# A gated scan and an fp8 projection on one core: turning the results back on VectorE instead of TensorE, with y eight steps behind the scan

## Chip, cores, metric

One Trainium2 chip, one core. The metric is device time in microseconds (us), the median of several executions.

## What is computed

x is 4 x 2048 x 512 in f32. Each row is normalised to xn. With z = sigmoid(xn Wz^T + bz) and b = z * (xn Wh^T + bh), a recurrence runs along the 2048 positions of each batch row:

```
a_t = 1 - z_t + 1e-8
h_t = a_t * h_(t-1) + b_t
out = x + h + y,   y = bf16(fp8(bf16(xn) / s_in) @ fp8(kernel / s_k) * s_in * s_k) + bias
```

All three weight matrices are 512 x 512. The two gate projections are kept near f32 accuracy by splitting: w = w_hi + w_lo and xn = n_hi + n_lo in f16, and three of the four products are summed.

## The kernel before

The 8192 rows of x are cut into 16 groups of 512 positions; a group has four tiles of 128 positions. A step s is one group and one block of 128 output features (eb = 0 to 3), so there are 64 steps. In a step the features lie on the partitions and the 512 positions on the free axis, so that the recurrence is one scan instruction. All orders are written by hand, one list per engine, with semaphores between them. Groups 0 and 1 are written out, the rest is a loop with four groups in its body.

Work on the tiles runs ahead of the steps: the statistics of tile s+7 and the splitting of tile s+6 are done in step s.

- VectorE (DVE) in step s: the gate b (L789, its input ph from PSUM), tile statistics (L590), add_x of step s-1 (L730), scan (L806), moments (L599), hy = h * unscale + y_biased (L815), then in `prepare` the scaling to fp8 (L669) and n_lo = xn - n_hi (L658).
- GpSimd (POOL): a from 1-z (L441), then in `scale_of_tile` four tiny instructions in a chain, var_eps (L404), a power for rstd (L407), mean_rstd (L409), shift (L413), and a copy of the last column of h into h_last (L450), which the scan four steps on starts from.
- ScalarE (ACT): z (L543), xn = x * rstd + shift (L468), 1-z (L551), n_hi (L478), n_bf (L481), y_bf from PSUM (L564), y_biased (L568), n_q (L489).
- TensorE (PE): 8 + 4 matmuls of 512 columns for pz (L844, L845, L851), the same for ph, four transposes of 128 x 128 f32 of hy of step s-1 into po (L881, `turn_back`), and four matmuls for py (L856). pz and py have one buffer each, ph and po two.
- SyncE (SP) issues every large transfer in order: loads of x groups, three transposing DMAs for each group (x_hi, x_lo, x_q) and one store of 1 MB.

x stays in a ring of four groups until add_x has read it; add_x (`out_sb = x + po`) reads po from PSUM and x from SBUF. At the start the weights are scaled and split: row sums on ACT, scaling by DVE in `scale_w` (L608), turning on PE, w_hi on ACT, w_lo on DVE (L616), and the fp8 rounding of the kernel on DVE and POOL (`kernel_power`, `round_kernel`, L419 to L425). The last step is done in two halves of 256 positions.

Of the kernel before, what the change touches and what calls it, by code (L numbers as in the profile page):

```python
# [15 lines left out]
AX_X = mybir.AxisListType.X  # L26
# [3 lines left out]
P = 128  # L30
# [9 lines left out]
WARM_UP = 18  # L40
SAFE_S_IN_SQUARED = 2.0 ** -6


def later(value):

    return not isinstance(value, int) or value > 0


def gated_scan_kernel(nc, x_in, wz_in, bz_in, wh_in, bh_in, kern_in, s_in_in, s_k_in, bias_in, out):
# [18 lines left out]

    with ExitStack() as ctx:
# [19 lines left out]
        minus_half = sb("minus_half", [P, 1], F32)  # L91
        unused = sb("unused", [P, 1], F32)
# [19 lines left out]
        kv = sb("kv", [P, EB, KB, P], F32)  # L112
        km = sb("km", [P, EB, KB, P], F32)
# [8 lines left out]
        rstd = sb("rstd", [P, 4], F32)  # L122
        mean_rstd = sb("mean_rstd", [P, 4], F32)
        shift = sb("shift", [P, 4], F32)
# [5 lines left out]
        n_bf = sb("n_bf", [P, 2, D], BF16)  # L130
# [9 lines left out]
        h = sb("h", [P, 2, GT], F32)  # L140
        h_last = sb("h_last", [P, B, EB], F32)
# [3 lines left out]
        out_sb = sb("out_sb", [P, 2, TT, E], F32)  # L145

        pz = ps("pz", [P, TT, P], F32)
        ph = ps("ph", [P, 2, TT, P], F32)
        py = ps("py", [P, TT, P], F32)
        po = ps("po", [P, 2, TT, P], F32)  # L150
        pw = ps("pw", [P, 2, KB, P], F32)


        x_loaded = [sem(f"x_loaded{i}") for i in range(XR)]
        tile_loaded = [sem(f"tile{i}_loaded") for i in range(TT + 1)]
# [3 lines left out]
        rows_loaded = sem("rows_loaded")  # L159
# [6 lines left out]
        last_stored = [sem(f"last_stored{i}") for i in range(EB + 1)]  # L166
# [4 lines left out]
        row_sums_ready = sem("row_sums_ready")  # L171
        w_scaled = sem("w_scaled")
# [3 lines left out]
        bias_row_ready = sem("bias_row_ready")  # L176
        cols_turned = sem("cols_turned")
# [8 lines left out]
        sp_waited = sem("sp_waited")  # L186
        pool_waited = sem("pool_waited")
        dve_waited = sem("dve_waited")
        act_waited = sem("act_waited")
# [4 lines left out]
        shift_ready = sem("shift_ready")  # L194
        xn_ready = sem("xn_ready")
        n_bf_ready = sem("n_bf_ready")
        n_lo_ready = sem("n_lo_ready")
        n_bf_used = sem("n_bf_used")
# [11 lines left out]
        h_last_ready = sem("h_last_ready")  # L210
# [18 lines left out]

        HEAD = 2
        ROUNDS = (G - HEAD) // B

        def all_groups(eng, group):
            for g in range(HEAD):
                group(g, g % B, g // B)
            with eng.Fori(0, ROUNDS) as c:
                for j in range(HEAD, HEAD + B):  # L240
                    group(c * B + j, j % B, c + j // B)
            for g in range(HEAD + ROUNDS * B, G):
                group(g, g % B, g // B)

        def there(n, end):

            return not isinstance(n, int) or n < end

        def tiles_at(g, r, q, eb, ahead, first):


            s = g * EB + eb
            if isinstance(s, int) and s < len(first):
                return [(TT + t, t % TT, (TT + t) // TT % B, (TT + t) // TT // B) for t in first[s]]
            if not there(s + ahead, TILES):
                return []
            after = (eb + ahead) // TT
            return [(s + ahead, (eb + ahead) % TT, (r + after) % B, q + (r + after) // B)]

        def tiles_before(g, r, q, eb, ahead, first):

            if eb:
                return tiles_at(g, r, q, eb - 1, ahead, first)
            if r:
                return tiles_at(g - 1, r - 1, q, EB - 1, ahead, first)
            return tiles_at(g - 1, B - 1, q - 1, EB - 1, ahead, first)

        HALVES = [slice(0, TT // 2), slice(TT // 2, TT)]  # L270

        def is_last(s):
            return isinstance(s, int) and s == STEPS - 1

        def x_rows(r, q):
            return x_in[r, bass.ds(q * GT, GT), :].rearrange("(t p) d -> p t d", p=P)

        def out_rows(r, q):
            return out[r, bass.ds(q * GT, GT), :].rearrange("(t p) d -> p t d", p=P)
# [4 lines left out]
        def _(sp):  # L284
            w_dram = [w.rearrange("(b p) d -> p b d", p=P) for w in (wz_in, wh_in)]

            def load_tile(t):
                sp.dma_start(x[:, t // TT, t % TT], x_in[t // TT, t % TT * P:(t % TT + 1) * P, :]).then_inc(
                    tile_loaded[t], 16)

            def load_w(eb):
                for w in range(2):
                    sp.dma_start(wnat[:, w, eb], w_dram[w][:, eb]).then_inc(w_loaded[w][eb], 16)
# [5 lines left out]
            load_tile(3)  # L299
            sp.dma_start(kern[:], kern_in.rearrange("(k p) e -> p k e", p=P)).then_inc(kern_loaded, 16)  # L300
            load_w(1)
            sp.dma_start(gate_rows[0:EB], bz_in.rearrange("(b p) -> b p", p=P)).then_inc(rows_loaded, 16)
            sp.dma_start(gate_rows[EB:2 * EB], bh_in.rearrange("(b p) -> b p", p=P)).then_inc(rows_loaded, 16)
            sp.dma_start(bias_row16[:], bias_in.rearrange("(b p) -> b p", p=P)).then_inc(rows_loaded, 16)
            load_tile(TT)
            load_w(2)

            def turn_group(g, i):  # L310

                sp.wait_ge(n_bf_ready, g * TT + TT)
                sp.sem_inc(sp_waited, 1)
                if later(g * EB - EB):
                    sp.wait_ge(ph_done, g * EB - EB)
                sp.sem_inc(sp_waited, 1)
                sp.dma_start_transpose(x_hi[:, i].rearrange("p t k c -> p (t k) c"), flat(n_hi[:, i])).then_inc(hi_turned[i], 16)
                sp.wait_ge(n_lo_ready, g * TT + TT)
                sp.sem_inc(sp_waited, 1)
                sp.dma_start_transpose(x_lo[:, i].rearrange("p t k c -> p (t k) c"), flat(n_lo[:, i])).then_inc(lo_turned[i], 16)  # L320
                sp.wait_ge(n_q_cast, g * TT + TT)
                sp.sem_inc(sp_waited, 1)
                sp.wait_ge(n_q_settled, g * TT + TT)
                sp.sem_inc(sp_waited, 1)
                if later(g * EB - EB):
                    sp.wait_ge(py_done, g * EB - EB)
                sp.sem_inc(sp_waited, 1)
                sp.dma_start_transpose(x_q[:, i].rearrange("p t k c -> p (t k) c"), flat(n_q[:, i])).then_inc(q_turned[i], 16)

            def store(g, r, q):  # L330

                sp.wait_ge(out_ready, g * EB + EB)
                sp.sem_inc(sp_waited, 1)
                sp.dma_start(out_rows(r, q), out_sb[:, r % 2]).then_inc(stored[r % 2], 16)


            pair = TT // 2
            sp.wait_ge(n_bf_ready, pair)
            sp.dma_start_transpose(x_hi[:, 0, 0:pair].rearrange("p t k c -> p (t k) c"), flat(n_hi[:, 0, 0:pair])).then_inc(first_hi_turned, 16)
            sp.wait_ge(n_lo_ready, pair)  # L340
            sp.dma_start_transpose(x_lo[:, 0, 0:pair].rearrange("p t k c -> p (t k) c"), flat(n_lo[:, 0, 0:pair])).then_inc(first_lo_turned, 16)
            sp.wait_ge(n_bf_ready, TT)
            sp.dma_start_transpose(x_hi[:, 0, pair:TT].rearrange("p t k c -> p (t k) c"), flat(n_hi[:, 0, pair:TT])).then_inc(hi_turned[0], 16)
            sp.dma_start(x[:, 1, 1:TT], x_rows(1, 0)[:, 1:TT]).then_inc(x_loaded[1], 16)
            sp.wait_ge(n_lo_ready, TT)
            sp.dma_start_transpose(x_lo[:, 0, pair:TT].rearrange("p t k c -> p (t k) c"), flat(n_lo[:, 0, pair:TT])).then_inc(lo_turned[0], 16)
            sp.wait_ge(n_q_cast, TT)
            sp.wait_ge(n_q_settled, TT)
            sp.dma_start_transpose(x_q[:, 0].rearrange("p t k c -> p (t k) c"), flat(n_q[:, 0])).then_inc(q_turned[0], 16)
# [617 lines left out]
```

## Time and profile before

| | |
|---|---|
| median of 3 runs | 462.22 us (462.12 to 462.39) |
| the profiled execution | 462.34 us, its span 460.3 us |
| PE busy | 428.9 us, 93% of the span |
| DVE busy | 345.4 us, 75% |
| ACT busy | 331.1 us, 72% |
| POOL busy | 172.1 us, 37% |
| DMA moved | 61.73 MB |

The span runs from the first to the last instruction; 2.0 us of the profiled execution lie around it. Busy PE is not PE at its peak, since its matmuls overlap; the distance from one start to the next is what a matmul costs. The same holds on DVE and ACT, where an instruction that waits for nothing starts some 0.08 us before the one ahead of it is booked as ended.

### The profile page before, as it was taken

The numbers are of one execution on the slowest core, as the hardware profiler recorded it, in microseconds if no ns is written. First come the engines' busy times: TensorE is split into PE (matmuls) and PEld (weight loads), VectorE is DVE, ScalarE is ACT, GpSimd is POOL, SyncE is SP. The second block draws the span as 40 slices with busy tenths as digits, with TensorE's granted clock in tenths as the row PEclk, the third lists the DMA queues.
The fourth block names the chain that finished last, engine by engine and source line by source line (L and its number), as shares of the span: only waits on it lengthen the run. The fifth ranks groups of instructions, "written<-read, shape, count | busy, mean of one in ns | idle before, by whom it ended". The sixth has DMA issues, their size and how long they took to land.

```text
span 460.3 us, 8024 instructions
## 1 busy us (share of the span) xinstructions
PE 428.9 (93%) x2112; PEld 214.0 (46%) x2112; DVE 345.4 (75%) x572; ACT 331.1 (72%) x542; POOL 172.1 (37%) x407
## 2 busy tenths in 40 slices
PE   0788689889999999999999999999999999999995
PEld 0543245334445445544544454444445445444543
DVE  4899977868777887778777877778777877776545
ACT  5978457877776777768776777768786787766443
POOL 4477625343243433433243433433243433431110
PEclk9999999999999999999999999999999999999999
DMA  7790251485575472745565472745565472724322
GB/s 251 186 294 2 46 117 67 80 240 101 132 180 141 138 181 96 143 177 97 139 172 141 135 184 92 143 177 95 138 172 143 133 182 96 138 93 93 78 82 70
DMA packets 120493, 61.73 MB, mean 134 GB/s; under 512 B 100992, under 2 KB 103560, under 8 KB 120456
## 3 DMA queue, kind: packets, MB, share of 16 engines
q1 hardware_dynamic: 120168, 61.36, 52.0%
q14 instruction: 28, 0.23, 0.1%
q8 instruction: 9, 0.15, 0.1%
q10 hardware_dynamic: 288, 0.00, 0.0%
HBM read 19.40 MB, written 16.78 MB: 79 GB/s over the span
## 4 chain that ended last, share of the span: by engine, by line
PE 78%; ACT 3%; issue 2%; DMA 2%; DVE 2%; POOL 1%; ACTq 0%; DVEq 0%; POOLq 0%; SPq 0%
PE pz L851 11%; PE py L856 11%; PE pz L844 10%; PE pz L845 10%; PE ph L851 10%; PE ph L844 10%; PE ph L845 10%; PE po L881 5%; DMA x_lo<-n_lo 1%; DMA x_q<-n_q 1%; ACT n_hi L478 1%; ACT n_bf L481 1%; POOL rstd L407 1%; ACT y_bf L564 1%; ACT n_q L489 0%
## 5 line engine op out<-in xcount | busy, mean ns | idle before, releaser
L789 DVE SCALAR_TENSOR_TENSOR b<-ph,bh_scaled,z 128x512 f32<-128x512 f32 x63 | 47.2, 749 | 88.2 <-PE ph L851 68.8
L844 PE MATMUL pz<-x_hi,w_hi 128*128 128x512 f16 x256 | 97.3, 380 | 3.1 <-DVE w_lo L616 3.1
L844 PE MATMUL ph<-x_hi,w_hi 128*128 128x512 f16 (+1 forms) x260 | 98.1, 378 | 0.0
L845 PE MATMUL ph<-x_hi,w_lo 128*128 128x512 f16 (+1 forms) x260 | 97.9, 378 | 0.0
L845 PE MATMUL pz<-x_hi,w_lo 128*128 128x512 f16 x256 | 97.5, 381 | 0.0
L543 ACT ACTIVATE z<-pz,cols,unscale 128x512 f32<-128x512 f32 x64 | 49.5, 774 | 54.7 <-PE pz L851 54.4
L806 DVE TENSOR_TENSOR_SCAN h<-a,h_last,b 128x512 f32<-128x512 f32 x63 | 80.5, 1278 | 3.9 <-POOL a L441 3.7
L468 ACT ACTIVATE xn<-x_ring,shift,rstd 128x512 f32<-128x512 f32 x64 | 51.9, 811 | 42.2 <-POOL shift L413 42.1
L441 POOL TENSOR_SCALAR a<-one_minus_z 128x512 f32<-128x512 f32 x64 | 39.9, 624 | 110.2 <-ACT one_minus_z L551 109.8
L404 POOL TENSOR_SCALAR var_eps<-moments 128x1 f32<-128x1 f32 x64 | 32.4, 507 | 125.9 <-DVE moments L599 124.4
L856 PE MATMUL py<-x_q,kq 128*128 128x512 bf16 x256 | 65.7, 379 | 2.2 <-DMA x_q<-n_q 2.2
L851 PE MATMUL pz<-x_lo,w_hi 128*128 128x512 f16 x256 | 65.7, 379 | 1.4 <-DMA x_lo<-n_lo 1.4
L851 PE MATMUL ph<-x_lo,w_hi 128*128 128x512 f16 (+1 forms) x260 | 65.9, 376 | 0.0
L564 ACT ACTIVATE y_bf<-py,s_product 128x512 bf16<-128x512 f32 x64 | 43.2, 675 | 17.6 <-PE py L856 17.6
L815 DVE SCALAR_TENSOR_TENSOR hy<-h,unscale,y_biased 128x512 f32<-128x512 f32 x63 | 47.4, 752 | 7.5 <-issue 3.8
L590 DVE BATCH_NORM_STATS2 stats<-x_ring 128x6 f32<-128x512 f32 x64 | 43.7, 683 | 5.8 <-DMA x_ring<-in_L_attn_x_dram 5.8
L568 ACT ACTIVATE y_biased<-y_bf,cols 128x512 bf16<-128x512 bf16 x64 | 46.2, 722 | 2.1
L407 POOL TENSOR_TENSOR rstd<-var_eps,minus_half 128x1 f32<-128x1 f32 x64 | 43.7, 682 | 5.3
L658 DVE TENSOR_TENSOR n_lo<-xn,n_hi 128x512 f16<-128x512 f32 x64 | 44.6, 697 | 0.3 <-issue 0.3
L881 PE MATMUL po<-ident,hy 128*128 128x128 f32 x252 | 38.1, 274 | 6.1 <-DVE hy L815 6.1
L730 DVE TENSOR_TENSOR out_sb<-x_ring,po 128x512 f32<-128x512 f32 x63 | 42.3, 671 | 0.8 <-PE po L881 0.8
L844 PEld LDWEIGHTS pz<-x_hi,w_hi 128*128 128x128 f16 x256 | 25.1, 98 | 34.5 <-DVE w_lo L616 2.5
(69 smaller groups left out, 506.2 us busy)
## 6 DMA issues: line engine op xcount, KB each, us to landing
out_dram<-out_sb SPq DMA_DIRECT2D x15, 1024.0 KB, 4.3
x_ring<-in_L_attn_x_dram SPq DMA_DIRECT2D x14, 1024.0 KB, 5.9
x_ring<-in_L_attn_x_dram SPq DMA_DIRECT2D x5, 256.0 KB, 5.4
w_natural<-in_L_attn_Wz_dram SPq DMA_DIRECT2D x4, 256.0 KB, 5.4
w_natural<-in_L_attn_Wh_dram SPq DMA_DIRECT2D x4, 256.0 KB, 5.7
x_ring<-in_L_attn_x_dram SPq DMA_DIRECT2D x1, 768.0 KB, 5.2
out_dram<-out_sb SPq DMA_DIRECT2D x3, 256.0 KB, 2.3
kern<-in_L_ffn_kernel_dram SPq DMA_DIRECT2D x1, 512.0 KB, 6.6
```

Of the source, the lines that this page charges most:

```text
L407: nc.gpsimd.tensor_tensor(rstd[:, i:i + 1], var_eps[:, i:i + 1], minus_half[:], ALU.pow).then_inc(rstd_chain, 1)
L468: nc.scalar.activation(xn[:, i], x[:, xslot, i], ACT.Identity, scale=rstd[:, i:i + 1], bias=shift[:, i:i + 1]).then_inc(xn_ready, 1)
L543: nc.scalar.activation(z[:, eb % 2], flat(pz[:]), ACT.Sigmoid, scale=unscale[:, 0, eb:eb + 1], bias=cols[:, eb:eb + 1]).then_inc(z_ready, 1)
L564: nc.scalar.activation(y_bf[:, eb % 2], flat(py[:]), ACT.Copy, scale=s_product[:]).then_inc(y_ready, 1)
L789: v.scalar_tensor_tensor(b[:, eb % 2], flat(ph[:, eb % 2]), bh_scaled[:, eb:eb + 1], z[:, eb % 2], ALU.add, ALU.mult).then_inc(b_ready, 1)
L806: v.tensor_tensor_scan(h[:, eb % 2], a[:, eb % 2], b[:, eb % 2], h_last[:, r, eb:eb + 1], ALU.mult, ALU.add).then_inc(h_ready, 1)
L815: v.scalar_tensor_tensor(hy[:, eb % 2], h[:, eb % 2], unscale[:, 1, eb:eb + 1], y_biased[:, eb % 2], ALU.mult, ALU.add).then_inc(hy_ready, 1)
L844: pe.matmul(dst, w_hi[:, w, kb, cut], x_hi[:, slot, tiles, kb], start=(kb == 0), stop=False)
L845: pe.matmul(dst, w_lo[:, w, kb, cut], x_hi[:, slot, tiles, kb], start=False, stop=False)
L851: last = pe.matmul(dst, w_hi[:, w, kb, cut], x_lo[:, slot, tiles, kb], start=False, stop=(kb == KB - 1))
L856: last = pe.matmul(py[:], kq[:, eb, kb], x_q[:, slot, :, kb], start=(kb == 0), stop=(kb == KB - 1))
L881: last = pe.transpose(po[:, eb % 2, t], hy[:, eb % 2, t * P:(t + 1) * P], ident[:])
```

## The change

The turn from features-on-partitions back to positions-on-partitions leaves TensorE. VectorE transposes each 32 x 32 block of hy (128 x 512 f32) into out_sb, and the block order that is still wrong is put right by the addresses of the stores: 16 blocks of 32 positions, one DMA for each 32 partitions, with pieces of 512 bytes in DRAM. For this the features of one step are every fourth one (weights, biases and kernel are read as "(p b) d" with b = eb), so the transposes write every fourth element. The residual x is loaded a second time in that same layout (x_again), and add_x is then an addition of SBUF to SBUF, both with a step of four elements. x_ring shrinks to three groups, po goes, pz and py get two buffers.

The y projection, hy, the turn and add_x run eight steps behind the scan (LAG), for which ten buffers of h are kept; the scan reads its start straight from them, and the h_last copy goes. Eight extra such units are put at steps 48, 50, 52, 54 and 60 to 63.

Normalising moves: POOL writes xn itself (x - mean) * rstd, 128 x 512, in place of ACT; minus_mean replaces mean_rstd and shift; n_hi on ACT now comes ahead of 1-z. For the first eight tiles POOL also writes n_bf. The first steps are rewritten: POOL scales the weight blocks 1 to 3, step 0 runs on PE in two halves, the first halves of x_hi and x_lo being turned early, and the fp8 kernel is rounded in steps 2 to 10. Everything is unrolled; the loop and the sem_inc instructions that stood behind waits are gone.

```diff
-            v.tensor_tensor(out_sb[:, r % 2, :, cut], x[:, r, :, cut], po[:, eb % 2], ALU.add).then_inc(out_ready, 1)
-            def turn_back(s, eb):
-                for t in range(TT):
-                    last = pe.transpose(po[:, eb % 2, t], hy[:, eb % 2, t * P:(t + 1) * P], ident[:])
+    LAG = 8
+    EXTRA_BACK = (48, 50, 52, 54, 60, 61, 62, 63)
+    def backs(s):
+        done = max(0, s - LAG) + sum(e < s for e in EXTRA_BACK)
+        return range(done, done + (s >= LAG) + (s in EXTRA_BACK))
+        def columns(eb, of, slot, blocks=slice(0, BLOCKS)):
+            return of[:, slot, blocks].rearrange("p j (e b) -> p j e b", b=EB)[:, :, :, eb]
+        def store(g):
+            sp.wait_ge(out_ready, g * EB + EB)
+            for quad in range(QUADS):
+                sp.dma_start(quad_rows(out, g, quad), out_sb[quad_parts(quad), g % 2]).then_inc(stored[g % 2], 16)
...
+            # POOL, normalise(t), in step s for t = s + 7, behind a(s)
+                nc.gpsimd.tensor_scalar(xn[:, i], x_tile(t), minus_mean[:, j:j + 1], rstd[:, j:j + 1],
+                                        ALU.add, ALU.mult).then_inc(xn_ready, 1)
...
+            # VectorE, step s
+                gate(s)
+                for t in to_measure:
+                    tile_stats(t)
+                scan(s)
+                for t in to_measure:
+                    tile_moments(t)
+                for k in backs(s)[:1]:
+                    add_y(k)
+                for t in to_split:
+                    low_part(t)
+                for k in backs(s)[:1]:
+                    turn_back(k)
+                for t in round_at(s):
+                    round_x(t)
+                for k in backs(s)[:1]:
+                    add_x(k)
+                for k in backs(s)[1:]:
+                    add_y(k)
+                    turn_back(k)
+                    add_x(k)
...
+                v.transpose(columns(eb, out_sb, g % 2), in_blocks(hy[:, k % 2])).then_inc(turned_back, 1)
+                v.tensor_tensor(columns(eb, out_sb, g % 2), columns(eb, out_sb, g % 2), columns(eb, x_again, g % 2),
+                                ALU.add).then_inc(out_ready, 1)
...
+            # TensorE, step s
+                if s >= 2:
+                    pe.wait_ge(z_ready, s - 1)
+                project_hi(pz[:, s % 2], 0, eb, g % 2)
+                project_lo(pz[:, s % 2], 0, eb, g % 2).then_inc(pz_done, 1)
+                if s >= 2:
+                    pe.wait_ge(b_ready, s - 1)
+                project_hi(ph[:, s % 2], 1, eb, g % 2)
+                project_lo(ph[:, s % 2], 1, eb, g % 2).then_inc(ph_done, 1)
+                for k in backs(s):
+                    project_y(k)
```

## Rows read from the trace of the kernel before

**Rows 1.** The page: the span, and each engine's busy time, share and instructions.

```profile
span 460.3 us, 8024 instructions
PE 428.9 (93%) x2112; PEld 214.0 (46%) x2112; DVE 345.4 (75%) x572; ACT 331.1 (72%) x542; POOL 172.1 (37%) x407
```

**Rows 2.** The chain that ended last, in order of time: start, us, what.

```profile
103.90 0.86 PE py L856 x4
...
447.34 0.86 PE py L856 x4
```

**Rows 3.** The timeline from 206.98 to 214.91 us: start, duration, engine, line, instruction.

```profile
206.98 0.60 PE L881 MATMUL po<-ident,hy 128*128 128x128 f32 x4
207.18 0.75 DVE L789 SCALAR_TENSOR_TENSOR b<-ph,bh_scaled,z 128x512 f32<-128x512 f32 x1 [1.06 <-PE ph L851]
207.41 1.03 PE L856 MATMUL py<-x_q,kq 128*128 128x512 bf16 x4
207.85 0.68 DVE L590 BATCH_NORM_STATS2 stats<-x_ring 128x6 f32<-128x512 f32 x1
208.25 0.62 POOL L441 TENSOR_SCALAR a<-one_minus_z 128x512 f32<-128x512 f32 x1 [1.53 <-ACT one_minus_z L551]
208.28 0.38 PE L844 MATMUL pz<-x_hi,w_hi 128*128 128x512 f16 x1
208.45 0.67 DVE L730 TENSOR_TENSOR out_sb<-x_ring,po 128x512 f32<-128x512 f32 x1
209.03 1.28 DVE L806 TENSOR_TENSOR_SCAN h<-a,h_last,b 128x512 f32<-128x512 f32 x1
210.23 0.15 DVE L599 BATCH_NORM_AGGREGATE moments<-stats 128x2 f32<-128x6 f32 x1
210.49 0.75 DVE L815 SCALAR_TENSOR_TENSOR hy<-h,unscale,y_biased 128x512 f32<-128x512 f32 x1
210.65 0.64 POOL L404 TENSOR_SCALAR var_eps<-moments 128x1 f32<-128x1 f32 x1 [1.78 <-DVE moments L599]
211.16 0.48 DVE L669 TENSOR_SCALAR n_f<-n_bf,s_inverse 128x512 fp8e4<-128x512 bf16 x1
211.37 0.67 POOL L407 TENSOR_TENSOR rstd<-var_eps,minus_half 128x1 f32<-128x1 f32 x1
211.55 0.69 DVE L658 TENSOR_TENSOR n_lo<-xn,n_hi 128x512 f16<-128x512 f32 x1
212.74 0.81 ACT L468 ACTIVATE xn<-x_ring,shift,rstd 128x512 f32<-128x512 f32 x1 [0.89 <-POOL shift L413]
213.46 0.61 ACT L551 ACTIVATE one_minus_z<-z 128x512 f32<-128x512 f32 x1
214.29 0.62 POOL L441 TENSOR_SCALAR a<-one_minus_z 128x512 f32<-128x512 f32 x1 [1.46 <-ACT one_minus_z L551]
```

**Rows 4.** The timelines of DVE and POOL between 51 and 59 us.

```profile
51.76 1.27 POOL L421 TENSOR_TENSOR kv<-kv,km 128x512 f32<-128x512 f32 x1
...
51.99 1.33 DVE L669 TENSOR_SCALAR n_f<-n_bf,s_inverse 128x512 fp8e4<-128x512 bf16 x1
...
57.69 0.74 POOL L441 TENSOR_SCALAR a<-one_minus_z 128x512 f32<-128x512 f32 x1
57.88 1.10 DVE L658 TENSOR_TENSOR n_lo<-xn,n_hi 128x512 f16<-128x512 f32 x1
```

**Rows 5.** The timeline: PE in step 0, the first gate on DVE, PE at step 8.

```profile
20.29 0.38 PE L844 MATMUL pz<-x_hi,w_hi 128*128 128x512 f16 x1 [2.19 <-DVE w_lo L616]
...
34.13 0.74 DVE L789 SCALAR_TENSOR_TENSOR b<-ph,bh_scaled,z 128x512 f32<-128x512 f32 x1
...
89.07 0.38 PE L844 MATMUL pz<-x_hi,w_hi 128*128 128x512 f16 x1
```

**Rows 6.** The timeline: the last matmuls of ph.

```profile
454.13 0.60 PE L851 MATMUL ph<-x_lo,w_hi 128*128 128x256 f16 x4
```

**Rows 7.** The page's DMA queues: packets, MB, share of 16 engines.

```profile
q1 hardware_dynamic: 120168, 61.36, 52.0%
```

More of the change, by code:

```diff
@@ L228, in flat @@
             return ap.rearrange("p t c -> p (t c)")
[L233 to L268, printed above, removed]
@@ L368, in _ @@
-            all_groups(sp, group)
-            last = G - 1
-            rows = out_rows(last % B, last // B)
-            for eb in range(EB - 1):
-                cut = slice(eb * P, (eb + 1) * P)
-                sp.wait_ge(out_ready, last * EB + eb + 1)
-                sp.dma_start(rows[:, :, cut], out_sb[:, last % 2, :, cut]).then_inc(last_stored[eb], 16)
-            cut = slice((EB - 1) * P, E)
+            load_w(1)
+            load_tile(4)
+            load_tile(5)
+            load_w(2)
@@ new lines, in _ @@
+            load_again(0)
+            load_group(5)
+            turn_hi(3)
+            turn_lo(3)
+            turn_q(1)
+            load_again(1)
+            for g in range(3, 12):
+                load_group(g + 3)
+                store(g - 3)
+                load_again(g - 1)
+                turn_hi(g + 1)
+                turn_lo(g + 1)
+                turn_q(g - 1)
+            load_group(15)
+            store(9)
+            load_again(11)
+            turn_q(11)
+            turn_hi(13)
@@ L377, in _ @@
+            turn_lo(13)
+            store(10)
+            load_again(12)
+            turn_q(12)
+            store(11)
+            load_again(13)
+            turn_hi(14)
+            turn_lo(14)
+            turn_q(13)
+            store(12)
+            load_again(14)
+            turn_hi(15)
+            turn_q(14)
+            turn_lo(15)
+            store(13)
+            load_again(15)
+            turn_q(15)
+            store(14)
             for half, tiles in enumerate(HALVES):
+                blocks = slice(tiles.start * P // BLOCK, tiles.stop * P // BLOCK)
@@ L378, in _ @@
                 sp.wait_ge(out_half_ready, half + 1)
-                sp.dma_start(rows[:, tiles, cut], out_sb[:, last % 2, tiles, cut]).then_inc(
-                    last_stored[EB - 1 + half], 16)
-            sp.wait_ge(stored[0], 16 * (G // 2))
-            sp.wait_ge(stored[1], 16 * (G // 2 - 1))
-            for done in last_stored:
-                sp.wait_ge(done, 16)
+                for quad in range(QUADS):
+                    sp.dma_start(quad_rows(out, G - 1, quad, blocks),
+                                 out_sb[quad_parts(quad), (G - 1) % 2, blocks]).then_inc(last_stored, 16)
@@ L473, in high_parts, with high_part @@
+            def high_part(t):
+                g, i = t // TT, t % TT
                 act.wait_ge(xn_ready, t + 1)
[L474 to L476 removed]
+                if i == 0 and g >= 2:
+                    act.wait_ge(hi_turned[g % 2], g // 2 * 16)
+                    if g == 2:
                         act.wait_ge(first_hi_turned, 16)
[L478 removed]
@@ L840, in project_hi, with warm_up @@
+            def warm_up(n):
+                for _ in range(n):
+                    pe.transpose(pz[:, 1, 0], ident[:], ident[:])
             def project_hi(dst, w, eb, slot, tiles=slice(0, TT)):
```

940 lines of the change are left out of this document (461 added, 479 removed).

## The prediction, made before the changed kernel was run

> **What bounds the kernel now.** I read the page first, then the chain that ended last, then the timeline of one steady stretch, then the two ends. The page puts PE at 93% of the span and DVE at 75% [rows 1]. The chain shows what that means: from 103.90 to 447.34 us it is PE alone, one py group for each step, 53 steps in 343.44 us, so 6.48 us a step [rows 2]. The reader is to see that in this stretch no other engine ends a wait. The timeline splits the 6.48: the four transposes of hy hold PE from 206.98 to 207.41, 0.43 us, and what is left, 6.05 us over 28 matmuls of 512 columns, is 0.216 us a matmul (the py four take 0.87 us, 207.41 to 208.28) [rows 3].
>
> Two other clocks run only just below it. DVE, read from start to start, spends 0.67 on the gate, 0.60 on the statistics, 0.58 on add_x, 1.20 on the scan, 0.67 on hy and 0.39 on the fp8 scaling; I take 0.15 for the moments and 0.61 for n_lo (booked 0.69, less the usual overlap): 4.87 us [rows 3]. And there is a ring from step to step: a, scan, moments, var_eps, power, xn, 1-z, next a. It went round in 6.04 us (208.25 to 214.29) [rows 3]. Taking work off PE therefore uncovers these two at once.
>
> Ahead of the steady stretch PE starts at 20.29, DVE reaches its first gate at 34.13, PE reaches step 8 at 89.07 [rows 5]. Eight steps of 6.48 are 52 us; the other 17 us are stalls in the weight preparation and the first groups.
>
> **PE after the change.** The transposes go. In steps 8 to 63 PE has 56 x 24 matmuls for pz and ph and all 64 x 4 for y: 1600 x 0.216 = 345.6 us. The eight extra y units move inside this sum and change nothing in it. Second buffers of pz and py, and y eight steps late, take away every short wait on ACT. A first step without y costs 24 x 0.216 = 5.18 us.
>
> **DVE after the change.** h_last was POOL's, so DVE loses nothing; it gains the block transpose, T. No row shows one. Below, the cheapest 512-column instruction is the fp8 scaling, 0.39; above, the scan, 1.20, at twice the pace of the others. The nearest is an f32 instruction with one SBUF input, the statistics, 0.60 [rows 3]; I take 0.60. The Trainium skill, page "VectorE: DVE Perf Modes", section "The three transpose paths", puts a bf16 128 x 128 at 311 ns; with one element a cycle for the other 384 columns my estimate from that page would be 0.71 booked, 0.63 from start to start, and the sum would rise by under 2 us. The step is 4.87 + 0.60 = 5.47 us, below PE's 6.05. From step 8 on DVE's whole list is 56 x 1.87 (gate, scan) + 64 x 1.85 (hy, T, add_x) + 49 x 0.75 (statistics, moments) + 50 x 0.61 + 57 x 0.39 = 313 us, 90% of PE's.
>
> **What is not free: POOL's new 128 x 512.** n_lo, whose two inputs both lie in SBUF, took 1.10 in place of 0.69 because a had started 0.19 us ahead of it; the fp8 scaling took 1.33 in place of 0.48 behind kv [rows 4]. One of the two engines stands still until the other is through. In the steady stretch before, a falls on the statistics and add_x, each with one SBUF input, and costs nothing (208.25 to 208.87) [rows 3]. Now xn comes to POOL, at the price of a, 0.62 [rows 3], and add_x becomes one more instruction with two SBUF inputs. xn starts one power behind the moments: var_eps ends with hy, as at 211.29, the power takes 0.67 [rows 3], so xn starts 1.8 to 2.3 us behind the moments. DVE is then at the end of T or in the fp8 scaling, add_x following; both can be held. I charge one full hold, 0.60: 6.07 us a step. a itself falls, by the ring, on the gate and statistics of the next step, where it is free; for hand-overs and partial hits I add 0.13. **The pace of steps 8 to 56 is 6.2 us**, DVE's, between 5.47 (no hold, then PE's 6.05 rules) and 6.67 (two holds).
>
> **The ring after the change.** Mean and shift (0.2 us each with their hand-overs) and ACT's xn (0.81) leave; POOL's xn (0.62 to 0.74) [rows 3, 4] and n_hi ahead of 1-z, which I price like 1-z at 0.61 [rows 3], enter. From a to the moments 1.98 as before; var_eps ends at 2.9; power at 3.65, or 4.05 if n_lo holds it; xn at 4.4 to 4.85; n_hi, 1-z and the hand-over 1.4: 5.8 to 6.3 us. It agrees with 6.2 and does not lower it.
>
> **ACT, SP, DMA.** ACT loses xn and is idle in part of each step already; it is hidden behind PE and DVE, and costs its 0.81 only were its list over 6 us. SP gets nine plain issues for a group instead of two. x_again adds 16.8 MB to the 61.36 MB that took 52% of the engines [rows 7]; at the same rate, 52% x 460 x (1 + 16.8/61.4) is 305 us, 71% of 430. The transposing DMAs have their data in step 4g+1 and are needed in 4g+4, some 12 us; that hides them. If the cover went, each us of lateness would cost 1 us for each of 14 groups.
>
> **The first steps.** Until the first gate DVE has six statistics with moments (5), row scales and two weight blocks (2), four n_lo (2.5), four w_lo (2.6), some twenty tiny ones at 0.15 to 0.2 (3.5) and waits for data of about 3 us: 18 to 20 us behind a start near 5, so gate 0 falls at 24 instead of 34.13 [rows 5]. fp8, kernel powers and hy are out of these steps and weight scaling is POOL's. Steps 1 to 3 cost DVE about 7 us each (0.75 x 2, w_lo 1.3, n_lo 0.6 x 2, small ones 1.2, gate and scan 1.87). In steps 4 to 7 POOL is the slowest: a, one xn with its chain (1.7), two n_bf (1.3) and half a kernel rounding (kv is 1.27 [rows 4], two of these or one and a cast), 5 to 7 us. 24 + 21 + 26 puts the end of step 7 at 71: **PE reaches step 8 at 71 instead of 89.07**, uncertain by 7.
>
> **The sum.** PE at step 8: 71. First gate of step 8: + 5.2. Steps 8 to 56: 49 x 6.2 = 303.8, and four extra units, 2.0 each with their waits, 8: gate 57 at 388, done at 388.8. From there statistics, n_lo and xn are over, DVE has 4 to 6 us a step and PE rules again: 144 matmuls are left (ph of step 59 to the end, nine y units), 31.1 us: 419.9. (PE alone would be there at 71 + 345.6 = 416.6.) Before, the span ended 5.6 us behind the last ph (454.13 + 0.60 = 454.7, span 460.3) [rows 1, 6]; now T and add_x stand in series in each half, about 0.9, and three more DMA issues, 1.3: 7.8. Span 427.7, and 2.0 around it (462.34 less 460.3): **430 us**. The profiled execution, 462.34, stands 0.1 above the median of the runs, which I neglect.
>
> **The rivals.**
> - PE alone rules, the holds fall on instructions that don't mind: 416.6 + 7.8 + 2.0 = 426, with a better start 419. For it: DVE's 313 us against 345.6. Against: the hand count of where xn falls.
> - Two holds a step, 6.67: 49 x 0.47 = 23 more, 453. For it: a has no fixed place once DVE lags.
> - The start gains nothing (POOL's longer list eats it): 18 more, 448.
> - **The other side: the step of four elements is dear.** T, and add_x with it, go at the scan's pace, 1.20 in place of 0.60: DVE's step is 7.4 us, 49 x 1.2 = 59 and some 5 in the extra units more: 494, slower. It decides from a pace of 6.85 on (32 us over 49 steps); T alone at 1.20 gives 6.8 and 462. No row has such a step, so nothing of before speaks against it but the even pace of all f32 instructions. The Trainium skill, page "SBUF — State Buffer", section "Specifications (TRN2)", is for it: 16-byte lines that want two hits each for full bandwidth, and a step of four f32 gives one.
> - The turns of x land late behind the 512-byte pieces: 2 us for each of 14 groups, 458.
>
> **How the numbers follow.** The forecast's case (426 to 442) 0.52; PE alone, under 426, 0.10; two holds 0.13; no gain at the start 0.08; late turns 0.04; dear steps 0.13. The range 418 to 456 leaves out the last, which is nearly all slower, and the edges. A difference of 0.2% is about what a measurement of this kernel can tell from none: faster 0.85, same 0.02, slower 0.13.
>
> **What would show it.** Right: PE at step 8 near 71; a steady step of 6.0 to 6.4 with waits of PE on the gate; T booked near 0.69; DVE over 85% busy; n_lo, fp8 or add_x with some instances 0.4 to 0.6 longer. Wrong: T or add_x at 1.2 in every instance; PE at step 8 past 80; PE waiting on x_hi or x_q in every group.

## The result, and the profile after

The change makes the kernel slower: 513.28 us median (510.68 to 514.86, 4 runs) against 462.2, a ratio of 1.110 (95% interval 1.105 to 1.115). The prediction was 430 us, faster, with a range to 456; it was wrong in sign. The profiled execution, at 514.86 us the longest of the four, has a span of 513.0 us at a mean granted TensorE clock of 0.923 (before: 460.3 us, 0.994).

The page of the changed kernel, first the busy times (to be held against [rows 1]), then the granted clock of PE in 40 slices (tenths), SyncE's DMA queue [rows 7] and the chain's shares:

```profile
span 513.0 us, 6433 instructions
PE 424.0 (83%) x1874; PEld 190.3 (37%) x1874; DVE 418.5 (82%) x633; ACT 277.5 (54%) x470; POOL 256.2 (50%) x359
...
PEclk9977996995999999999989999989989799699995
...
q1 hardware_dynamic: 177776, 78.14, 67.3%
...
DVE 31%; POOL 28%; issue 18%; ACT 14%; PE 4%; DMA 1%; DVEq 1%; POOLq 0%; SPq 0%; ACTq 0%
```

PE was the whole chain between 104 and 447 us [rows 2]; now it is 4% of it. DVE and POOL hand the end to each other. PE lost 238 matmuls and yet is busy nearly as long; more of them ran at the lower clock (some 70 of the 1000 single matmuls of 512 columns on x_hi are booked at about 0.63 us in place of 0.38; before, 8). DVE gained 73 us.

The groups of two lines and what normalising became (line, engine, operation, count, then busy us, mean ns of one, idle before):

```profile
L724 DVE STREAM_TRANSPOSE out_sb<-hy 128x512 f32<-128x512 f32 x63 | 69.7, 1107 | 0.7
L731 DVE TENSOR_TENSOR out_sb<-out_sb,x_again 128x512 f32<-128x512 f32 x63 | 70.8, 1124 | 0.6
L424 POOL TENSOR_SCALAR xn<-x_ring,minus_mean,rstd 128x512 f32<-128x512 f32 x64 | 77.4, 1209 | 7.0
L413 POOL TENSOR_SCALAR var_eps<-moments 128x1 f32<-128x1 f32 x64 | 38.9, 608 | 120.5 <-DVE moments L604 119.9
```

T takes 1.07 to 1.19 us in all 63 instances, add_x 1.06 to 1.18 in 61 of 63 (the other two 1.47 and 2.17). The prediction had both at about 0.69 booked, and priced 1.20 only as a rival.

A steady pair of steps from the timeline, answering to [rows 3] (start, duration, engine, line, instruction; in brackets the idle time before and its releaser):

```profile
248.90 1.50 POOL L424 TENSOR_SCALAR xn<-x_ring,minus_mean,rstd 128x512 f32<-128x512 f32 x1
249.67 0.73 DVE L697 SCALAR_TENSOR_TENSOR b<-ph,bh_scaled,z 128x512 f32<-128x512 f32 x1
...
250.43 0.63 ACT L503 ACTIVATE n_hi<-xn 128x512 f16<-128x512 f32 x1 [4.17 <-POOL xn L424]
250.97 0.61 ACT L569 ACTIVATE one_minus_z<-z 128x512 f32<-128x512 f32 x1
...
251.66 0.62 POOL L464 TENSOR_SCALAR a<-one_minus_z 128x512 f32<-128x512 f32 x1 [1.26 <-ACT one_minus_z L569]
...
252.37 1.28 DVE L711 TENSOR_TENSOR_SCAN w_natural<-a,w_natural,b 128x512 f32<-128x512 f32 x1 [1.36 <-POOL a L464]
...
257.36 0.81 POOL L464 TENSOR_SCALAR a<-one_minus_z 128x512 f32<-128x512 f32 x1 [1.27 <-ACT one_minus_z L569]
257.59 0.75 DVE L697 SCALAR_TENSOR_TENSOR b<-ph,bh_scaled,z 128x512 f32<-128x512 f32 x1
...
260.11 0.72 DVE L716 SCALAR_TENSOR_TENSOR hy<-w_natural,unscale,y_biased 128x512 f32<-128x512 f32 x1
260.27 1.21 POOL L413 TENSOR_SCALAR var_eps<-moments 128x1 f32<-128x1 f32 x1 [2.11 <-DVE moments L604]
260.74 0.69 DVE L651 TENSOR_TENSOR n_lo<-xn,n_hi 128x512 f16<-128x512 f32 x1
261.35 1.09 DVE L724 STREAM_TRANSPOSE out_sb<-hy 128x512 f32<-128x512 f32 x1
...
262.29 0.41 DVE L683 TENSOR_SCALAR n_f<-n_bf,s_inverse 128x512 fp8e4<-128x512 bf16 x1
262.49 1.76 POOL L424 TENSOR_SCALAR xn<-x_ring,minus_mean,rstd 128x512 f32<-128x512 f32 x1
262.61 1.08 DVE L731 TENSOR_TENSOR out_sb<-out_sb,x_again 128x512 f32<-128x512 f32 x1
263.61 0.74 DVE L697 SCALAR_TENSOR_TENSOR b<-ph,bh_scaled,z 128x512 f32<-128x512 f32 x1
...
265.52 0.62 POOL L464 TENSOR_SCALAR a<-one_minus_z 128x512 f32<-128x512 f32 x1 [1.26 <-ACT one_minus_z L569]
```

From gate to gate the second step takes 6.02 us, DVE without a gap: T 0.94 and add_x 1.00 from start to start, where 0.60 and 0.58 had been put. The first takes 7.92. Its xn took 1.50 us instead of 0.77 and ended with the gate; ScalarE does n_hi ahead of 1-z and waited for xn; so 1-z, then a, then the scan were late, and DVE stood 1.36 us. In the second step POOL is held twice, var_eps (0.19 us when it is free, here 1.21) and xn (1.76), while hy, n_lo and add_x keep their times. **The holds do fall, but nearly all on POOL**, and DVE pays one step later through n_hi, 1-z and a. Of the 48 xn from 92.8 to 450 us, 21 take 0.77 us and 26 take 1.37 to 2.34; on DVE seven instances in the same stretch are longer than their kind (four hy, two add_x, one n_f). The ring from a to a takes 5.70 us where xn is free (251.66 to 257.36) and 8.16 where it is held (to 265.52). Of the 2.46 more, var_eps (1.21 for 0.19) and xn (1.76 for 0.77) make 2.0, and 0.8 is the scan, which stands behind DVE's own gate and statistics (258.85); the power, shorter by 0.3, gives some back. The two kinds mostly alternate; the pace from the gate of step 20 (186.21) to that of step 44 (355.91) is 7.07 us.

The gates of DVE split the miss of the span against the prediction's own milestones. Step 8's gate stands at 92.9 (put at 71 + 5.2 = 76.2): 16.7 us. Steps 8 to 48 took 291.4 us, 7.28 a step (put at 6.2): 43.4. Steps 48 to 56 took 66.9 (put at 57.6 with four extra units): 9.3. From the gate of step 56 to the end 61.8 (put at 45.9): 15.9. The sum is 85.3, which is 513.0 less 427.7.

Waits over the whole run, first those of the engines, then those of SyncE's queue (engine and line, the releaser, us in total, times, longest):

```profile
ACT n_hi L503 <- POOL xn L424: 164.4, 56, 6.6
...
DVE w_natural L711 <- POOL a L464: 39.2, 23, 4.6
...
PE pz L858 <- DMA x_hi<-n_hi: 29.6, 10, 10.1
...
DVE h_first L711 <- POOL a L464: 13.7, 8, 2.7
...
DVE b L697 <- PE ph L864: 8.3, 5, 2.3
```

```profile
SPq L321 <- DVE out_sb L731: 150.3, 15, 13.8
SPq L291 <- ACT n_hi L503: 47.0, 13, 25.2
SPq L282 <- POOL n_bf L429: 26.9, 2, 21.4
```

The scan waits 52.9 us for a in all. SyncE waits once for 21.4 us, in the load of an x group that needs POOL's n_bf, and the turns of the next group stand behind it in the queue. That is part of why PE reaches step 8 at 85.49 and not at 71:

```profile
85.49 0.61 PE L858 MATMUL pz<-x_hi,w_hi 128*128 128x512 f16 x1 [10.12 <-DMA x_hi<-n_hi]
85.89 0.63 PE L859 MATMUL pz<-x_hi,w_lo 128*128 128x512 f16 x1
```

### The profile page after: what moved, and what is told of

Its sections match the earlier page's. It is cut to its first block, busy times and chain, and to the rows that moved or that the text cites. A ratio compares the mean times of both kernels' runs of the same rounds, so it can differ in the third digit from the quotient of the medians.

```text
span 513.0 us, 6433 instructions
## 1 busy us (share of the span) xinstructions
PE 424.0 (83%) x1874; PEld 190.3 (37%) x1874; DVE 418.5 (82%) x633; ACT 277.5 (54%) x470; POOL 256.2 (50%) x359
## 4 chain that ended last, share of the span: by engine, by line
DVE 31%; POOL 28%; issue 18%; ACT 14%; PE 4%; DMA 1%; DVEq 1%; POOLq 0%; SPq 0%; ACTq 0%
POOL xn L424 10%; DVE out_sb L724 7%; POOL var_eps L413 6%; DVE out_sb L731 6%; DVE hy L716 5%; POOL rstd L418 4%; DVE b L697 4%; ACT y_biased L532 3%; DVE w_natural L711 3%; ACT one_minus_z L569 3%; ACT y_bf L526 2%; ACT n_q L516 2%; ACT n_bf L509 2%; POOL minus_mean L415 2%; POOL n_bf L429 1%
## 5 line engine op out<-in xcount | busy, mean ns | idle before, releaser
L858 PE MATMUL pz<-x_hi,w_hi 128*128 128x512 f16 (+1 forms) x260 | 105.0, 404 | 30.3 <-DMA x_hi<-n_hi 29.6
L503 ACT ACTIVATE n_hi<-xn 128x512 f16<-128x512 f32 x64 | 40.1, 629 | 164.4 <-POOL xn L424 164.4
L859 PE MATMUL pz<-x_hi,w_lo 128*128 128x512 f16 (+1 forms) x260 | 104.9, 404 | 0.0
L413 POOL TENSOR_SCALAR var_eps<-moments 128x1 f32<-128x1 f32 x64 | 38.9, 608 | 120.5 <-DVE moments L604 119.9
L464 POOL TENSOR_SCALAR a<-one_minus_z 128x512 f32<-128x512 f32 x64 | 47.4, 741 | 99.2 <-ACT one_minus_z L569 98.3
L424 POOL TENSOR_SCALAR xn<-x_ring,minus_mean,rstd 128x512 f32<-128x512 f32 x64 | 77.4, 1209 | 7.0
L731 DVE TENSOR_TENSOR out_sb<-out_sb,x_again 128x512 f32<-128x512 f32 x63 | 70.8, 1124 | 0.6
L864 PE MATMUL pz<-x_lo,w_hi 128*128 128x512 f16 (+1 forms) x260 | 69.5, 392 | 1.9 <-DMA x_lo<-n_lo 1.9
L724 DVE STREAM_TRANSPOSE out_sb<-hy 128x512 f32<-128x512 f32 x63 | 69.7, 1107 | 0.7
L711 DVE TENSOR_TENSOR_SCAN w_natural<-a,w_natural,b 128x512 f32<-128x512 f32 x27 | 34.5, 1279 | 23.9 <-POOL a L464 23.3
L532 ACT ACTIVATE y_biased<-y_bf,cols 128x512 bf16<-128x512 bf16 x64 | 46.2, 722 | 3.4 <-DVE hy L716 1.4
(69 smaller groups left out, 506.5 us busy)
```

Source lines behind the costliest of these rows:

```text
L413: nc.gpsimd.tensor_scalar(var_eps[:, i:i + 1], moments[:, i, 1:2], XN_SCALE ** -2, EPS * XN_SCALE ** -2, ALU.mult, ALU.add).then_inc(rstd_ ...
L424: nc.gpsimd.tensor_scalar(xn[:, i], x_tile(t), minus_mean[:, j:j + 1], rstd[:, j:j + 1], ALU.add, ALU.mult).then_inc(xn_ready, 1)
L532: nc.scalar.activation(y_biased[:, k % 2], y_bf[:, k % 2], ACT.Identity, bias=cols[:, 2 * EB + k % EB:2 * EB + k % EB + 1]).then_inc(y_bia ...
L724: v.transpose(columns(eb, out_sb, g % 2), in_blocks(hy[:, k % 2])).then_inc(turned_back, 1)
L731: v.tensor_tensor(columns(eb, out_sb, g % 2), columns(eb, out_sb, g % 2), columns(eb, x_again, g % 2), ALU.add).then_inc(out_ready, 1)
L858: pe.matmul(dst, w_hi[:, w, kb, cut], x_hi[:, slot, tiles, kb], start=(kb == 0), stop=False)
```

## The experiments

Times are single runs unless an interval is given; a kernel before on the same chip took 462.4 to 463.0. "Pace" is the mean from gate 20 to gate 44, 24 steps, read from the timeline. The four runs of the changed kernel lie between 510.7 and 514.9 us, so a difference of some 4 us between single runs is not clear of that spread. In the diffs waits and .then_inc are left out and lines are joined.

**The step of four elements.**

```diff
# t_dense
-                v.transpose(columns(eb, out_sb, g % 2), in_blocks(hy[:, k % 2]))
+                v.transpose(in_blocks(turned[:, k % 2]), in_blocks(hy[:, k % 2]))
-                v.tensor_tensor(columns(eb, out_sb, g % 2), columns(eb, out_sb, g % 2), columns(eb, x_again, g % 2), ALU.add)
+                v.tensor_tensor(columns(eb, out_sb, g % 2), in_blocks(turned[:, k % 2]), columns(eb, x_again, g % 2), ALU.add)
# runs32, in columns()
-            return of[:, slot, blocks].rearrange("p j (e b) -> p j e b", b=EB)[:, :, :, eb]
+            return of[:, slot, blocks].rearrange("p j (b e) -> p j b e", b=EB)[:, :, eb]
```

> The block transpose writes a dense buffer of its own; only add_x still takes the step of four, reading x_again and writing out_sb. If the step of four is what makes the transpose cost 1.107 us, it falls to about 0.69 booked, DVE loses 64 x 0.4 = 26 us and the time falls to 485 to 490. If the transpose of f32 costs 1.1 wherever it writes, nothing moves (511 to 515). add_x stays at 1.12 if the write or the read of x_again decides, and falls only if it was the read of out_sb.

> Only the address pattern of the four feature blocks in out_sb and x_again changes, from every fourth element to runs of 32 neighbours, for the transpose and for add_x; the features land in other columns of the output. If the step of four is the cost, both instructions fall from 1.11 to about 0.69, DVE loses 64 x 0.8 = 51 us and the time falls to 455 to 465. If an f32 transpose is dear in itself, only add_x falls and the time is 480 to 490. If POOL's ring sets the pace, both fall and the time stays above 490.

t_dense took 497.0 us, runs32 475.4. The same four groups in runs32, whose features therefore come out in other columns:

```profile
L724 DVE STREAM_TRANSPOSE out_sb<-hy 128x512 f32<-128x512 f32 x63 | 44.4, 705 | 0.7
L731 DVE TENSOR_TENSOR out_sb<-out_sb,x_again 128x512 f32<-128x512 f32 x63 | 44.0, 698 | 0.6
...
L424 POOL TENSOR_SCALAR xn<-x_ring,minus_mean,rstd 128x512 f32<-128x512 f32 x64 | 67.7, 1058 | 7.0
L413 POOL TENSOR_SCALAR var_eps<-moments 128x1 f32<-128x1 f32 x64 | 21.2, 331 | 106.1 <-DVE moments L604 105.5
```

Same data, same instructions, other access pattern: 1107 to 705 ns and 1124 to 698 ns, 52 us of DVE booked, 38 us of time; 475.4 is still 10 above the 455 to 465 expected. The 38 do not all come off DVE's list: GpSimd's var_eps and xn, both in the ring, fall too (608 to 331 and 1209 to 1058 ns, 27 us in all), as less is held. The runs don't part the two ways. t_dense expected 485 to 490 and gave 497: T fell to 706 ns but add_x stayed at 1112, though one of its inputs was dense. So I asked which operand matters. write4 steps by four only in the result, read4 only in x_again:

> T writes a dense buffer, add_x reads it and x_again in runs (so it adds x of other columns) and writes out_sb in steps of four elements. If the write in steps of four is dear: add_x stays at 1.1 us and the time at 495-499. If the read is: add_x 0.70 us, time 472-478.

> T writes a dense buffer, add_x reads it, reads x_again in steps of four and writes out_sb in runs of 32 (so the columns of the output are other ones). If the read in steps of four is dear: add_x 1.1 us, time 495-499. If the write is: 0.70 us, 472-478. If both are dear by themselves, both kernels show 1.1.

add_x took 1108 ns in write4 and 1098 in read4: **one operand in steps of four is enough, be it read or written, and a second or third adds nothing.** The times were 488.6 and 497.9. DVE's instruction times are the same, but var_eps averages 472 ns in write4 and 589 in read4, 7.5 us over its 64 instances and in the ring, so less is held in write4; why, and whether that is all of the 9 us, stays open.

**Normalising on POOL.** xn_on_act gives it back to ScalarE; z_first leaves it and only puts n_hi behind 1-z.

```diff
# xn_on_act: POOL computes the shift, ScalarE writes xn
-                nc.gpsimd.tensor_scalar(xn[:, i], x_tile(t), minus_mean[:, j:j + 1], rstd[:, j:j + 1], ALU.add, ALU.mult)
+                nc.gpsimd.tensor_tensor(shift[:, j:j + 1], minus_mean[:, j:j + 1], rstd[:, j:j + 1], ALU.mult)
+                nc.scalar.activation(xn[:, t % 4], x_tile(t), ACT.Identity, scale=rstd[:, j:j + 1], bias=shift[:, j:j + 1])
```

> xn goes back to ScalarE (0.81 us there) and POOL computes a shift (0.2 us) in place of the 128 x 512. If the holds between xn on POOL and VectorE's instructions with two SBUF inputs cost time, the alternating 0.77 and 1.8 us go, and with them some 0.5 us a step on average: 480 to 495. If DVE's list alone sets the pace, it stays at 508 to 515.

> ScalarE computes 1-z ahead of n_hi in every step, so that a no longer waits for xn by way of n_hi; POOL's own order (xn of the last step, then a) stays. If the ring from step to step sets the pace, it gets 0.5 to 1 us shorter a step and the time falls by 20 to 40 us, to 475 to 495. If DVE's list sets it, nothing moves beyond 5 us.

xn_on_act: 496.4 us, pace 6.68, just outside its 480 to 495. z_first: 506.5, pace 6.85, although xn was held longer there (mean 1463 ns); that is 6.8 us gained where 20 to 40, or under 5, had been expected. So, as far as one run tells, the way from a late xn to the scan over n_hi and 1-z is real, but it is only part of it; moving the 128 x 512 from POOL to ScalarE gives 16.8 us, with var_eps still held (mean 569 ns), so it isn't the price of all holds. The sum of DVE's list alone (6.0 us a step) doesn't explain 7.07.

**The order of SyncE.** hi_first issues turn_hi and turn_lo of group g+1 ahead of store(g-3) and load_again(g-1).

> In the steady groups SyncE issues the turns of x_hi and x_lo for the next group ahead of the four stores and the four second loads, not behind them; nothing else is changed. Theory that the turn's place in SyncE's list costs time: TensorE's 29.6 us of waits for x_hi fall under 10 us and the time from 513 to 490-500. Rival that VectorE's list sets the pace and the waits for x_hi only fill time that TensorE has over: the waits go, the time stays within 5 us (508-515). Second rival, that the second load, now later, holds add_x at each group's start: 515-530.

519.7 us, 6.4 slower. The waits for x_hi halve (14.8 us), and those for x_q grow from 4.8 us to 32.1:

```profile
PE py L876 <- DMA x_q<-n_q: 32.1, 12, 5.3
```

In the changed kernel the stores start about a step before the turn's data is there (243.75 against 251.09 in one group). Put behind the turns, they and the second loads come ahead of the turn of x_q, which is now late. This other order is no better. What PE's waits for x_hi cost in the change it doesn't show, since they didn't go.

**The first steps.** bf_on_act sets POOL_BF to 0. start does this:

```diff
# start: on DVE behind row_scale, with scale_w gone from POOL
+                for w in range(2):
+                    v.tensor_scalar(wnat[:, eb, w], wnat[:, eb, w], row_inv[:, w, eb:eb + 1], W_TOP, ALU.mult, ALU.mult)
...
# and on ScalarE, sum_rows(0, s + 2) and sum_rows(1, s + 2) ahead of high_part
```

> ScalarE writes n_bf of the first eight tiles, as it does for all later ones; GpSimd loses eight instructions of 128 x 512 and SyncE its wait of 21 us for them. If GpSimd's list is what makes the first eight steps slow: TensorE reaches step 8 at 78-81 instead of 85.5 and the time is 505-509. If the rows' sums and the weight blocks chain the steps (12 us for each of steps 0 to 2): step 8 at 84-86, time 510-514.

> VectorE scales weight blocks 1 to 3 right behind their row scales, in place of GpSimd behind its a and n_bf, and ScalarE takes the row sums of block s+2 ahead of the n_hi of that step. If the chain row sum, row scale, weight scaling, turn, split sets steps 0 to 2: they take 7-9 us each instead of 12, TensorE reaches step 8 at 72-77, time 500-505. If the inputs' arrival or x sets them: under 3 us of change.

bf_on_act: 510.3 us, gate of step 8 at 87.8 instead of 92.9. PE began step 8 at 73.3 instead of 85.5 and then waited for other things. start: 508.6, gate of step 3 at 48.4 instead of 54.7. The 5.1 us that bf_on_act had at step 8 became 3.0 at the end, which is smaller than the spread of the changed kernel's runs; start had 4.7 at step 8 (gate at 88.1) and kept it. Both ended above what their theory asked, 505 to 509 and 500 to 505.

**All together.** The step of four can be had away with the features in the reference's order if partition 32q + c of step eb holds feature 128q + 32eb + c. The first try, quads_all, combined everything, hi_first too:

```diff
# quads: runs32 and
-            w_dram = [w.rearrange("(p b) d -> p b d", b=EB) for w in (wz_in, wh_in)]
+            w_dram = [w.rearrange("(q b c) d -> b q c d", b=EB, c=BLOCK) for w in (wz_in, wh_in)]
-                mine = kern[:].rearrange("p k (c b) -> p k c b", b=EB)[:, :, :, eb]
+                mine = kern[:].rearrange("p k (q b c) -> p k b q c", b=EB, c=BLOCK)[:, :, eb]
```

> All edits together: the turned features lie in runs of 32 (feature 128q + 32eb + c on partition 32q + c, weights and biases loaded for that), ScalarE normalises x, ScalarE writes all n_bf, VectorE scales the weight blocks, row sums early, turns of x_hi and x_lo ahead of stores and second loads. If the causes (step of four about 38 us, held xn 10-17, first steps 10, late turns 10) are separate and add up: 440-450 us. If they overlap, because one engine's list rules after the first of them is mended: 455-468.

518.2 us, a miss of 50 and more; two things in it stand out. The biases were loaded as twelve columns of single elements, and ScalarE could issue nothing else:

```profile
1.65 3.56 ACTq L479 DMA_DIRECT2D cols<-in_L_attn_bz_dram  x4
5.24 12.36 ACTq L481 DMA_DIRECT2D cols<-in_L_attn_bh_dram  x4
17.63 9.12 ACTq L483 DMA_DIRECT2D bias<-in_L_ffn_bias_dram  x4
26.78 1.28 ACT L486 ACT_TABLE_LOAD   x1 [26.78 <-issue]
```

And it had hi_first in it: at each change of group one step took 10 to 13 us from gate to gate, the others 6. The two were taken out together, so neither has a price of its own. With the biases loaded as rows and turned on TensorE, and SyncE's order as in the change, a square of four (lead runs the statistics one tile further ahead from step 8 on):

> Runs of 32 elements in the reference's feature order (biases loaded as rows and turned on TensorE), n_bf of the first tiles by ScalarE, weight blocks scaled on VectorE, row sums early; the turns stand where the change has them. Sum of the single runs: runs of 32 475.4, less 3.0 (n_bf) and 4.7 (weights): 466-470. If part of them was hidden behind VectorE's dear list and shows now: under 464; if TensorE's waits for x_hi now rule: 470-476.

> As q_start, and ScalarE normalises x in place of GpSimd, so that no 128 x 512 of GpSimd but a is left in the steady steps. In the step-of-four kernel this gave 16.8 us. If that came from holds behind add_x of 1.1 us, half is gone with runs of 32 (xn 1.06 us there in place of 1.21): 456-462. If the pace is now that of TensorE and of x_hi: within 3 us of q_start.

> As q_start, and from step 8 on statistics, xn, n_hi and n_lo run one tile (one step) further ahead. In runs of 32, TensorE waited 20.7 us for x_hi because it is ready two steps ahead of VectorE's step. If those waits set the pace: they fall under 8 us and the time is 8-14 us under q_start. If VectorE's list sets it: within 3 us of q_start.

> Both. If holds and late turns are separate causes: 445-452. If ScalarE's list (xn back on it, 5.8 us a step) rules then: 458-464.

477.1, 460.9, 477.6 and 462.3 us: the first 7 above its 466 to 470, the last 10 above its 445 to 452. The lead does nothing, not even to the waits for x_hi (15.0 and 14.6 us without xn on ScalarE, 10.8 and 11.1 with it), of which 8 to 9 us are one wait ahead of the first step. So it doesn't show what those waits cost. xn on ScalarE is worth 16.2 us with runs of 32 as well, not half of it. q_act_start is level with the kernel before (463.0 on that chip), but starts 11 us late (PE's first pz at 26.3; 14.8 in the change). Three runs settle the rest:

```diff
# q_pieces: a weight block in four loads; Wh of block 0 on ScalarE's queue, first turns ahead of load_w(2)
-                    sp.dma_start(wnat[:, eb, w], w_dram[w][eb])
+                    for q in range(QUADS):
+                        sp.dma_start(wnat[quad_parts(q), eb, w], w_dram[w][eb, q])
```

> The changed kernel with ScalarE normalising x, n_bf by ScalarE, weight blocks scaled on VectorE and row sums early; the step of four stays. If causes add up, 513 less 16.8 and some 7: 487-491, and the step of four then accounts for all above 450-461. If the step of four only cost time because GpSimd's holds fell on add_x: under 475.

> The same with runs of 32 elements, weights and biases loaded as in the changed kernel (so the features come out in other columns). q_act_start took 460.9 with TensorE at step 8 only at 86.7; with the contiguous loads step 8 is at 77-80 and every steady step takes 6.04 on TensorE: 450-453. If the late start was made good later: 458-461.

> q_act_start (all in the reference's order) with each weight block loaded in four pieces of 32 partitions, Wh of block 0 on ScalarE's queue, and the bias rows turned between the halves of step 0. If the one load of shape 4 x 32 x 512 per block is what made the start late: TensorE's first matmul of pz at 16-18 instead of 26.3, step 8 at 78-81, time 451-455, 2% faster than before. If more issues on SyncE eat it: 458-463, same as before.

act_start, with xn, n_bf, weights and row sums changed and the step of four kept: 486.8 us, pace 6.83. runs_act_start, the same with runs of 32 (columns as in runs32): 448.6, pace 6.10. The difference is 38.2 us; alone, in runs32, it was 37.9. **q_pieces, 448.0 us (447.35 to 451.6, 6 runs) against 462.4, ratio 0.970 (0.968 to 0.973), computes the whole reference and is faster than both kernels.** It had been expected at 451 to 455. It and q_act_start differ in four things at once (loads in pieces, the queue, the order of the first turns, the place where the biases are turned), so the 13 us are theirs together. Its page:

```profile
span 446.2 us, 6578 instructions
...
PE 404.0 (91%) x1876; PEld 187.3 (42%) x1876; DVE 377.9 (85%) x640; ACT 335.7 (75%) x542; POOL 160.9 (36%) x345
```

Stretches of q_pieces (from:to, us, then busy time and count of PE, PEld, DVE, ACT and POOL, granted clock, DMA share, GB/s):

```profile
88.00:280.00 192.00, 183.44 (x838) 82.38 (x836) 171.67 (x278) 154.44 (x244) 72.34 (x158) 0.97 0.89 191
280.00:330.00 50.00, 50.00 (x233) 22.66 (x232) 45.22 (x75) 41.39 (x68) 17.20 (x40) 1.00 0.90 190
330.00:446.00 116.00, 99.33 (x462) 45.16 (x460) 99.20 (x153) 78.08 (x124) 26.30 (x52) 0.96 0.81 159
```

One stretch of the kernel before:

```profile
186.00:356.00 170.00, 170.00 (x840) 84.11 (x839) 128.98 (x209) 128.31 (x208) 62.38 (x160) 1.00 0.57 144
```

The same stretch of the changed kernel, and its end:

```profile
186.00:356.00 170.00, 151.70 (x677) 64.76 (x676) 148.28 (x219) 100.40 (x171) 89.35 (x121) 0.98 0.75 167
...
451.00:513.00 62.00, 46.15 (x225) 21.73 (x223) 54.19 (x67) 31.58 (x49) 8.77 (x13) 0.92 0.61 136
```

In q_pieces PE has no gap from 280 to 330 us; there the step is PE's, as the prediction wanted for its rival "PE alone". In the stretch shown of the changed kernel PE stands 18 of 170 us.

## Why the prediction was wrong

**What bounds before, and PE's sum: right.** 6.05 us a step without the transposes; PE starts its steps 6.04 us apart in q_pieces, once DVE and POOL let it.

**The price of T and add_x: the step that failed.** "I take 0.60" for T and 0.58 kept for add_x were sized from rows of dense instructions, and the text itself said that no row has such a step. Measured in the changed kernel 0.94 and 1.00 from start to start, 0.76 a step more. The rival "the step of four elements is dear" named the mechanism, with a chance of 0.13 and a price of 64 us; the edit that undoes it gave 37.9 and 38.2. The rival's price was too high, as 1.20 was. Put into the prediction's own sum, 0.76 more makes a step of 6.96 us, close to the measured pace of 7.07; that closeness is luck, since DVE's list is 6.02 a step and the rest reaches it through the ring. Yet 475.4 us without it is still slower than before, so it isn't the whole answer. The Trainium skill, page "SBUF — State Buffer", section "Specifications (TRN2)", wants two hits in each 16-byte line for full bandwidth; the measured factor is 1.57 and 1.61, in its direction. The Trainium skill, page "VectorE: DVE Perf Modes", section "The three transpose paths", is where the prediction's estimate of 0.71 booked for T came from; in runs of 32 it is 0.705, in steps of four 1.107.

**Holds: right that they come, wrong in who pays.** One hold of 0.60 on DVE was put at a step, and only 0.4, on the power, in the ring. DVE's times show seven in 48 steps; POOL's xn is 0.77 free and mostly 1.5 to 1.95 held, and the ring, put at 5.8 to 6.3, goes round in 5.70 when xn is free and in 8.16 when it is held. The sign of it stood in [rows 3]: var_eps, 128 x 1, took 0.64 us beside hy, whose two inputs lie in SBUF. The step after shows var_eps and, of the same size, shift:

```profile
217.13 0.50 POOL L404 TENSOR_SCALAR var_eps<-moments 128x1 f32<-128x1 f32 x1 [2.22 <-DVE moments L599]
...
218.85 0.19 POOL L413 TENSOR_SCALAR shift<-mean_rstd 128x1 f32<-128x1 f32 x1 [0.20 <-POOL mean_rstd L409]
```

So before the change GpSimd already gave way beside hy. Moving xn off POOL is worth 16.8 us, and 16.2 with runs of 32, where add_x is short. The Trainium skill, page "SBUF — State Buffer", section "SBUF: two separate sides", has one shared pair of ports for GpSimd and for a VectorE instruction with two SBUF inputs or in a two-port mode, and whichever starts first keeps it for its whole instruction. In the step shown xn started 0.12 us ahead of add_x (262.49, 262.61) and still came out as the longer one, but 0.20 behind n_f, which add_x followed without a gap (262.29). If n_f had the pair first, the trace agrees; by add_x alone it doesn't, and no run parts the two. In the step before, xn (248.90) started behind add_x and was the held one, as the section has it.

**The first steps: mis-sized.** PE was put in step 8 at 71; it was there at 85.5, and gate 8 at 92.9. The first gate was near (26.2 for 24). But steps 1 to 3 are a chain from row sums over scaling, turn and split, and took 9.5 us each to gate 3, not 7, and SyncE's queue held the turn behind POOL's n_bf. The four counted lists of single engines; no list was full (DVE 50.6 of the first 90 us). In q_pieces gate 8 stands at 76.7, the predicted 76.2, so the size was within reach, not with this order.

**"From there PE rules again": wrong.** After gate 56 DVE is busy 54.2 of 62 us in the changed kernel, PE 46.2 (the last row of the experiments). Twelve units of hy, T and add_x, four of them extra, are DVE's. Even q_pieces takes 57.1 us from gate 56 to the end, not 45.9, with neither engine full (PE 46.7, DVE 46.2); what holds the end there stays open. That term alone would have made the sum 441.

**Late turns and DMA.** The rival (0.04) priced them at 2 us a group. PE waited ten times for x_hi, 29.6 us, of which 10.1 ahead of step 8. Against a cost in the steady steps: DMA is 1% and PE 4% of the chain that ended last, and DVE waited only 8.3 us for ph in the whole run. No run took the waits away, so their cost is argued and not measured.

**The account.** From 513.3: xn 16.8, weight and row sum order 4.7, n_bf 3.0 would give 488.8; together they gave 486.8. The step of four takes it to 448.6. The causes add up to within 2 us, which is less than single runs can tell. What is left in runs_act_start, a span of 446.7 against 427.7 predicted, is 0.6 less than put up to gate 8 (75.6), 5.1 more to gate 48, 3.4 more to gate 56 and 11.2 more at the end.

## What to carry to other kernels

Where no row shows an access pattern, the sum is to be made with its bound too, beside the nearest row (here 0.60 and 1.20, measured 0.94 and 1.00): a layout that suits the stores may be paid for by every element on VectorE. A hold between VectorE and GpSimd has to be followed on the one that is held, through every instruction queued behind its result. At the ends of a kernel follow the chain from engine to engine; the sum of each engine's list is only a floor.

## What the hardware showed that I had not expected

- A VectorE instruction on f32 with one operand in steps of four elements takes 1.10 us for 512 columns (add_x in write4 and read4; T, with only its result so, 1.107), in runs of 32 it takes 0.70; three such operands (1.124) take hardly longer than one.
- On GpSimd var_eps, 128 x 1, took 1.21 us instead of 0.19 beside hy and n_lo (260.27 to 261.48, n_lo booked to 261.43): it outlasted two VectorE instructions, not one. Its mean over 64 is 608 ns in the change and 331 in runs32.
- A load of a weight block as 4 x 32 x 512 in one DMA let the next work start late: ScalarE's first row sum at 9.29 us, against 6.29 with the block as 128 x 512 and 6.84 with four loads of 32 partitions. That the shape alone does it wasn't tried apart.
- Twelve loads of 128 single elements kept ScalarE's queue issuing for 25 us (1.65 to 26.75).
- After a wait of 10.12 us for x_hi, PE's matmuls of 512 columns stood 0.43 us apart (85.49, 85.89) instead of 0.216, the granted clock then at the lower of its levels, 1.2 of 2.4 GHz (0.50 from 85.5 to 89.5 us, 0.98 from there to 91). What that cost the kernel was not measured.
